# A DLRM tower on one core: dense columns by layout, layer 2 as samples x outputs, last layer on VectorE, Gram transposed from PSUM, 8 tables in block 1, layer 1 ahead of the Gram

**Profiler page.** The page is one execution under the profiler, slowest core; times in us unless marked ns, Lnnn a source line. Parts: engine busy times, 40 slices in busy tenths (PEclk is TensorE's granted clock), DMA queues, the critical chain, the costliest instruction groups (busy, mean ns, idle before and its releaser), DMA issues.

```text
span 400.8 us, 14744 instructions
## 1 busy us (share of the span) xinstructions
PE 348.9 (87%) x6528; PEld 334.6 (83%) x6528; DVE 268.0 (67%) x477; ACT 136.2 (34%) x291; POOL 249.7 (62%) x263
## 2 busy tenths in 40 slices
PE   0668645899798989999899989999999989999986
PEld 0558535799698989899889989898989979899986
DVE  4999449778393948768485939587676939490220
ACT  3244221233253234333352325223342325233442
POOL 5887777777767673777577774767477765710000
PEclk9999986999999999999999999999999999999998
DMA  7667553423243222423142323323232413200000
GB/s 234 212 187 248 150 163 80 108 70 96 58 106 87 73 79 59 105 68 96 49 113 76 93 64 84 88 79 79 61 110 61 105 52 93 79 20 0 0 0 2
DMA packets 20403, 35.95 MB, mean 90 GB/s; under 512 B 6589, under 2 KB 9277, under 8 KB 20380
## 3 DMA queue, kind: packets, MB, share of 16 engines
q1 hardware_dynamic: 12188, 18.86, 16.2%
q0 software_dynamic: 8192, 16.79, 15.7%
HBM read 35.62 MB, written 0.01 MB: 89 GB/s over the span
## 4 chain that ended last, share of the span: by engine, by line
PE 79%; DVE 11%; issue 3%; DMA 3%; ACT 2%; SPq 1%; DVEq 0%
PE lk L322 17%; PE lk L324 17%; PE gm L355 13%; PE mx L382 11%; DVE onehot L581 8%; PE mx L394 7%; PE tp L341 7%; PE mx L378 4%; DMA idb<-in_id_columns_dram 3%; DVE table_lo L563 3%; PE mx L402 2%; PE mx L371 2%; ACT eT L473 1%; ACT h2T L508 0%; DVE gram_i L596 0%
## 5 line engine op out<-in xcount | busy, mean ns | idle before, releaser
L298 POOL DMA_INDIRECT rows<-in_tbl_dram,ids_sb x256 | 248.9, 972 | 102.7 <-issue 73.9
L581 DVE TENSOR_SCALAR onehot<-idb,row_of 128x513 fp32r<-128x513 int32 x320 | 211.3, 739 | 39.9 <-PE lk L324 23.7
L322 PE MATMUL lk<-onehot,table_hi 128*128 128x256 f32 x640 | 162.1, 293 | 22.5 <-DVE table_lo L563 18.1
L324 PE MATMUL lk<-onehot,table_lo 128*128 128x256 f32 x640 | 156.9, 285 | 0.0
L322 PEld LDWEIGHTS lk<-onehot,table_hi 128*128 128x128 f32 x640 | 123.5, 193 | 23.2 <-issue 21.4
L324 PEld LDWEIGHTS lk<-onehot,table_lo 128*128 128x128 f32 x640 | 123.2, 192 | 0.0
L355 PE MATMUL gm<-eT 128*27 128x27 f32 x4096 | 54.8, 194 | 19.3 <-issue 8.1
L355 PEld LDWEIGHTS gm<-eT 128*27 128x27 f32 x4096 | 45.3, 105 | 29.7 <-issue 27.1
L588 DVE COPY gram_sb<-gm 128x432 f32<-128x432 f32 x16 | 14.4, 900 | 78.4 <-PE gm L355 78.4
L481 ACT ACTIVATE eT<-tp 128x512 f32<-128x512 f32 (+1 forms) x80 | 46.0, 596 | 60.9 <-PE tp L341 60.8
L382 PE MATMUL mx<-featsT,weights 117*128 117x128 f32 x384 | 56.1, 284 | 0.5 <-issue 0.3
(11 more groups left out here) (29 smaller groups left out, 121.4 us busy)
## 6 DMA issues: line engine op xcount, KB each, us to landing
idb<-in_id_columns_dram SPq DMA_DIRECT2D x40, 258.0 KB, 3.4
weights<-in_tbl_dram SPq DMA_DIRECT2D x10, 512.0 KB, 3.7
rows<-in_tbl_dram,ids_sb POOLq DMA_INDIRECT x256
dense_sb<-in_r_dense_features_dram SPq DMA_DIRECT2D x16, 64.0 KB, 2.0
weights<-in_W_top_dram SPq DMA_DIRECT2D x1, 702.0 KB
weights<-in_W_top_dram SPq DMA_DIRECT2D x1, 512.0 KB, 6.7
gram_i<-in_W_top_dram SPq DMA_DIRECT2D x1, 256.0 KB, 4.0
weights<-in_W_top_dram SPq DMA_DIRECT2D x1, 256.0 KB, 2.7
```

Source lines behind the costliest of these rows:

```text
L298: pool.indirect_dma_start(rows[t % T][:, x - NM, :], None, tables[f], bass.IndirectOffsetOnAxis(ids_sb[:, t, f:f + 1], 0)).then_inc(rows_i ...
L322: pe.matmul(lk[q % 2][:, h, :], table_hi[:, j, c, :], onehot[u][:, c, BS * h:BS * h + BS], start=(c == 0), stop=False)
L324: last_mm = pe.matmul(lk[q % 2][:, h, :], table_lo[:, j, c, :], onehot[u][:, c, BS * h:BS * h + BS], start=False, stop=(c == VC - 1))
L581: dve.tensor_scalar(onehot[u][:, c, 0:IDP * IDW], idb[n % 2][:, :, 0:IDW], row_of[:, c:c + 1], None, ALU.is_equal).then_inc(onehot_ok, 1)
```

**Starting point.**

| | before |
|---|---|
| median of 3 runs | 403.0 us |
| profiled execution, its own time | 402.9 us |
| its span in the profile | 400.8 us |
| TensorE matmul (PE) busy | 348.9 us, 87% |
| VectorE (DVE) busy | 268.0 us, 67% |
| ScalarE (ACT) busy | 136.2 us, 34% |
| GpSimd (POOL) busy | 249.7 us, 62% |
| chain that ended last, by engine | PE 79%, DVE 11%, issue 3%, DMA 3%, ACT 2% |

**Task.**

```python
# B = 2048 samples, F = 26 tables, D = 128; ids [2048, 26]; tables of 1000 to 125000 rows
e = jnp.stack([tbl_f[ids[:, f]] for f in range(26)], axis=1)        # [B, 26, 128]
sd = jnp.einsum('bfd,bd->bf', e, dense)                             # dense: [B, 128]
ss = jnp.einsum('bfd,bgd->bfg', e, e)
z = jnp.concatenate([dense, sd, ss[:, iu, ju]], axis=1)             # iu, ju: upper triangle, 325 pairs
h = jnp.concatenate([z, dense], axis=1)                             # [B, 607]
h = jnp.maximum(h @ W_top1 + b_top1, 0.0)                           # 607 -> 512
h = jnp.maximum(h @ W_top2 + b_top2, 0.0)                           # 512 -> 256
y = h @ W_top3                                                      # 256 -> 1
```

**Modification.**

- The dense features are laid out as columns on the host, so that a DMA writes `dT` directly; ScalarE copies them to `eT` (`dense_out`), and the turn of the dense rows is gone.
- Layer 2 has the hidden activations as the stationary operand and the weights as the moving one: 4 matmuls of 256 columns in place of 8 of 128, and its output is samples x outputs.
- Bias, ReLU and the last layer are two VectorE instructions on that output (`last_layer`); `layer3`, `h2_out` and `y_of_psum` are gone.
- The two copies of the Gram to SBUF are gone; VectorE transposes it straight from PSUM.
- The first block looks up 8 tables, and gathers the other two of the ten for its two tiles; tables 8 and 9 of the ten are loaded for the second block on.
- In a later block, layer 1 of the last block's tile b stands before the Gram of tile a.
- The one-hot pairs are made in another order, and TensorE waits for a whole pair; the small weights are loaded at the start.

```diff
-                sp.dma_start(dense_sb[:, t % T, :], dense_t[:, t, :]).then_inc(dense_in[t % T], 16)
+                    sp.wait_ge(mx_filled, mx_at["h1b", t - T] + 1)
+                sp.dma_start(dT[:, t % T, :], dense_columns[t]).then_inc(dense_in[t % T], 16)
...
+            raw_slot_free(sp, 7)
             sp.dma_start(w1s, W_top1[0:D, :]).then_inc(w1s_in, 16)
             sp.dma_start(w1, W_top1[D:D + Z, :].rearrange("(k p) n -> p k n", p=ZK)).then_inc(w1_in, 16)
+            load_table(9)
             load_ids(1, 0)
+            load_ids(1, 1)
+            raw_slot_free(sp, 9)
+            sp.dma_start(w2, W_top2.rearrange("(k p) n -> p k n", p=P)).then_inc(w2_in, 16)
...
+            def layer2(t):
+                pe.wait_ge(mx_copied, OUT * t + 2)
+                for k in range(M1):
+                    if k == 2:
+                        pe.wait_ge(mx_copied, OUT * t + 3)
+                    last_mm = pe.matmul(mx[1][:, 0:M2, :].rearrange("p m b -> p (m b)"), h1T[:, k, :], w2[:, k, :],
+                                        start=(k == 0), stop=(k == M1 - 1))
+                last_mm.then_inc(mx_filled, 1)
...
+            def later_block(s):
                 for j in range(NM):
+                    if j % 2 == 0:
+                        wait_lookup(s, j // 2, False)
+                    look_up(j, range(VC))
                     if j == 1:
-                        turn_feats(s - 1, 1, 10 * s - 5, 1)
-                gram(s, 0, False)
-                layer1(1, 0, 10 * s - 4, 0, 10 * s - 5)
-                layer1(1, 1, 10 * s - 3, 1, 10 * s - 5)
-                turn(s, 1, 0, False)
-                turn(s, 1, 1, False)
-                layer2(10 * s - 2, 0, 10 * s - 4)
-                turn(s, 1, 2, False)
-                turn_feats(s, 0, 10 * s - 1, 1)
-                layer3(10 * s, 0, 10 * s - 2)
-                turn(s, 1, 3, False)
-                layer1(0, 0, 10 * s + 1, 1, 10 * s - 1)
-                turn(s, 1, 4, False)
-                layer1(0, 1, 10 * s + 2, 0, 10 * s - 1)
-                gram(s, 1, False)
-                layer2(10 * s + 3, 1, 10 * s + 1)
+                        turn_feats(T * s - 1, 1)
+                    if j in (3, 5, 7, 9):
+                        later_turn(s, 0, (j - 3) // 2)
+                layer1(T * s - 1, 1)
+                gram(T * s, 0, T * FILLS * s + T + FILLS, PAIRS * s + PAIRS - 1)
+                later_turn(s, 1, 0)
+                later_turn(s, 1, 1)
+                layer2(T * s - 1)
+                later_turn(s, 1, 2)
+                turn_feats(T * s, 0)
+                later_turn(s, 1, 3)
+                layer1(T * s, 0)
+                gram(T * s + 1, 1, T * FILLS * s + T + 2 * FILLS, PAIRS * s + PAIRS - 1)
+                layer2(T * s)
...
+            def features(t):
+                dve.wait_ge(gram_done, t + 1)
                 dve.transpose(gram_i[:, :, :].rearrange("p g f -> p (g f)"),
-                              gram_sb[:, :, :].rearrange("p g i -> p (g i)")).then_inc(gram_turned, 1)
-
-            def feats_out(t):
+                              gm[:, :, 0:ITEMS].rearrange("p i f -> p f i")).then_inc(gram_turned, 1)
...
+            def last_layer(t):
+                i = mx_at["h2", t]
+                dve.wait_ge(mx_filled, i + 1)
+                if t > 0:
+                    dve.wait_ge(y_ok, t)
+                dve.tensor_tensor(h2[:, :], mx[i % 2][:, 0:M2, :].rearrange("p m b -> p (m b)"), b2[:, :],
+                                  ALU.add).then_inc(h2_taken, 1)
+                dve.wait_ge(h2_taken, t + 1)
+                dve.scalar_tensor_tensor(h2[:, :], h2[:, :], 0.0, w3[:, :], ALU.max, ALU.mult,
+                                         accum_out=y_sb[:, t:t + 1]).then_inc(y_ok, 1)
...
             dve.wait_ge(row_of_ok, 1)
+            for q in range(PAIRS0):
+                compare_ids(0, q)
                 table_low(2 * q)
                 table_low(2 * q + 1)
+            table_low(8)
             compare_ids(1, 2)
+            features(0)
+            table_low(9)
             dve.wait_ge(w1s_in, 16)
             dve.wait_ge(w1d_in, 16)
             dve.tensor_tensor(w1s, w1s, w1d, ALU.add).then_inc(w1s_ok, 1)
+            compare_ids(1, 0)
+            compare_ids(1, 1)
+            dve.wait_ge(last_in, 32)
+            for s in range(1, S):
+                a, last_b = T * s, T * s - 1
+                features(last_b)
+                last_layer(a - T)
+                compare_ids(s, 3)
+                compare_ids(s, 4)
+                if s + 1 < S:
+                    compare_ids(s + 1, 2)
+                    compare_ids(s + 1, 0)
+                features(a)
+                last_layer(last_b)
                 if s + 1 < S:
                     compare_ids(s + 1, 1)
```

More of the change, by code:

```diff
@@ L42, in feature_rows, with dlrm_tower_kernel @@
     return rows
-def dlrm_tower_kernel(nc, dense, ids, id_columns, tables, W_top1, b_top1, W_top2, b_top2, W_top3, y):
+def dlrm_tower_kernel(nc, dense_columns, ids, id_columns, tables, W_top1, b_top1, W_top2, b_top2, W_top3, y):
     fp32 = mybir.dt.float32
@@ L52, in dlrm_tower_kernel @@
     P = 128
-    B, D = dense.shape
+    N, D, _ = dense_columns.shape
     F = len(tables)
@@ L73, in dlrm_tower_kernel @@
     NM = len(LOOKED)
-    PAIRS = NM // 2
+    NM0 = 8
+    PAIRS, PAIRS0 = NM // 2, NM0 // 2
     RAW = 3
+    RAW_AT = (0, 1, 2, 0, 1, 2, 0, 1, 2, 2)
+    RAW_COUNT = [RAW_AT[:j + 1].count(RAW_AT[j]) for j in range(NM)]
     order = slot_order(F)
-    assert NM % 2 == 0 and ITEMS == 27
+    assert PAIRS == 5 and PAIRS0 == 4 and ITEMS == 27
     Z = F * (F + 1) // 2
@@ L84, in dlrm_tower_kernel, with fills_of, fills_before, pairs_before @@
     assert M1 == 4 and M2 == 2
[L87 to L100, removed]
+    QUADS = [list(range(x, min(x + QUAD, F))) for x in range(NM, F, QUAD)] + [list(range(NM0, NM))]
+    FILLS = len(QUADS) - 1
+    EXTRA = FILLS
+    assert FILLS == 4
+    def fills_of(t):
+        return ([EXTRA] if t < T else []) + list(range(FILLS))
+    def fills_before(t, k):
+        return sum(len(fills_of(u)) for u in range(t)) + fills_of(t).index(k)
+    def pairs_before(s):
+        return PAIRS0 + PAIRS * (s - 1) if s > 0 else 0
+    pair_order = [(0, q) for q in range(PAIRS0)]
+    MADE = (2, 0, 1, 3, 4)
     for s in range(1, S):
-        pair_order += [(s, 2), (s, 0), (s, 1), (s, 3), (s, 4)]
+        pair_order += [(s, q) for q in MADE]
     pair_at = {what: i for i, what in enumerate(pair_order)}
[L104 to L118, removed]
+    assert all(pair_at[s, q] == pairs_before(s) + MADE.index(q) for s in range(1, S) for q in range(PAIRS))
+    MX = ("feats", "h1a", "h1b", "h2")
+    mx_at = {(what, t): len(MX) * t + i for t in range(N) for i, what in enumerate(MX)}
+    OUT = len(MX) - 1
     ctx = ExitStack()
@@ L132, in dlrm_tower_kernel @@
         idb = [sb(f"idb{j}", [P, IDP, IDW + 1], int32) for j in range(2)]
-        rows = [sb(f"rows{j}", [P, F - NM, D]) for j in range(T)]
-        dense_sb = sb("dense_sb", [P, T, D])
+        rows = [sb(f"rows{j}", [P, F - NM0, D]) for j in range(T)]
         eT = sb("eT", [P, BS, PITCH])
@@ L155, in dlrm_tower_kernel @@
         tp = [pb(f"tp{j}", [P, QUAD, P]) for j in range(2)]
-        gm = [pb(f"gm{j}", [P, HALF, SLOT]) for j in range(2)]
+        gm = pb("gm", [P, GT, SLOT])
         mx = [pb(f"mx{j}", [P, 4, P]) for j in range(2)]
@@ L166, in dlrm_tower_kernel @@
         w1_in = sem("w1_in")
-        rest_in = sem("rest_in")
+        b1_in = sem("b1_in")
+        w2_in = sem("w2_in")
+        last_in = sem("last_in")
         y_out = sem("y_out")
-        rows_in = [[sem(f"rows_in{j}_{k}") for k in range(FILLS)] for j in range(T)]
+        rows_in = [[sem(f"rows_in{j}_{k}") for k in range(FILLS + 1)] for j in range(T)]
         pool_steps = sem("pool_steps")
@@ L190, in dlrm_tower_kernel @@
         mx_copied = sem("mx_copied")
+        h2_taken = sem("h2_taken")
+        y_ok = sem("y_ok")
         W1S, W2 = ZC * N1, (ZC + 1) * N1
@@ L197, in dlrm_tower_kernel, with raw_slot_free @@
         w2 = weights[:, W2:W2 + M1 * N2].rearrange("p (k n) -> p k n", k=M1)
-        w1d = gram_i[:, :, :].rearrange("p f i -> p (f i)")[:, 0:N1]
+        w1d = h1T[:, :, :].rearrange("p m b -> p (m b)")
         def raw_table(j):
-            return weights[:, VC * D * (j % RAW):VC * D * (j % RAW) + VC * D]
+            return weights[:, VC * D * RAW_AT[j]:VC * D * RAW_AT[j] + VC * D]
+        def raw_slot_free(eng, j):
+            eng.wait_ge(hi_ok, j + 1)
+            eng.wait_ge(lo_ok, j + 1)
         block = ctx.enter_context(nc.Block())
@@ L209, in _ @@
             ids_t = ids.rearrange("(p n) f -> p n f", n=N)
-            dense_t = dense.rearrange("(p n) d -> p n d", n=N)
-            raw_t = [tables[f].rearrange("(p c) d -> p (c d)", c=VC) for f in LOOKED[:NM]]
+            raw_t = [tables[f].rearrange("(p c) d -> p (c d)", c=VC) for f in LOOKED]
             def load_ids(s, q):
@@ L243, in _ @@
```

(224 more changed lines are left out.)

169 lines of the change are left out of this document (57 added, 112 removed).

**Predicted.** TensorE was taken as the limit from 78.6 us on, VectorE as leading most of the first block. Savings of 17 us (seven blocks), 15.5 (first block) and 0.8 (end) summed to 33 us, so 369.7 us, range 362 to 380.

**After the run.** The kernel now needs 1.6% more time.

The changed kernel took 409.1 us (median of 4 runs, 408.77 to 410.57), the kernel before beside it 402.9 us: a ratio of 1.016, with a 95% interval from 1.014 to 1.019. It is slower. The profiled execution has a span of 406.8 us, against 400.8 us before.

The account below looks back on a forecast made before the run.

Parts of the forecast that it names:

- 2.4 us a block, 17 us in seven: Later blocks: work and waits leaving TensorE's order shorten each of seven blocks by 2.4 us, 17 us together.
- The strongest way to slower: Later blocks: late one-hots for the last two pairs stall TensorE some 5 us each, about 405 us; slower had chance 0.03.
- the 5.6 us of waits for the last copy of looked-up rows: Before the Gram of tile a, over seven blocks: hidden behind layer 1, 0.8 us a block.
- The first block was forecast 15.5 us shorter: First block ends near 63 us, not 78.6: eight tables bring the last split 7.5 us earlier, 8 us of waiting go.
- the load of ids: First block: an 8.09 us load behind the weights holds the Gram's copy until 61.66 us; loading ids earlier removes the wait.
- The end was forecast 0.8 us shorter: End of the kernel, after the blocks: without layer 3 it gives 0.8 us.

**Why the prediction was wrong.**

**The cause of the slower time.** The changed kernel loads TensorE's code again in every second pass of its loop, which costs 35 us of a span of 406.8 us. Its loop was moved, by a first block with 82 fewer TensorE instructions in the records, to a place where that is needed. With 100 instructions of dummy work (25 small matmuls) ahead of the first block, and nothing else changed, the kernel took 375.1 us in place of 409.1, and the 16 KB code packets fell from 39 to 13, the number of the kernel before. With 256 such instructions (64 matmuls) it took 409.5 us with 40 packets; and the kernel before, moved by 132 instructions, took 459.0 us in its one run in place of 404.0, with 67 packets. So the comparison of before and after is one of a well laid loop with a badly laid one. With both laid well, the change is worth 7% (0.933, interval 0.925 to 0.941).

**The step that failed** was the one that summed the loop as seven blocks that each get shorter, "2.4 us a block, 17 us in seven". Three of the seven passes got 7.4 to 11.5 us longer. The step took what the kernel before showed, code that stays loaded from the second pass on, for a property of the loop. It was one of the loop's place. The strongest way to slower that the prediction named, one-hot matrices that come late and cost 5 us in each of seven blocks, would have given about 405 us. That is near the 409.1 measured, but by another mechanism. The trace of the changed kernel has no wait of TensorE for VectorE in the loop; what there is, is "issue", 17.3 us at the lookups and 12.2 us at the Grams from 77 us on.

**What a badly laid pass costs.** It costs 10 to 13.5 us in the changed kernel, and 7 to 11.5 us in the kernel before. In the third pass of the changed kernel TensorE stands for 4.09 us at the jump back and, two matmul instructions later, for 2.21 us; it stands again inside the two Grams, for 2.1 us together. The granted clock falls to half within the first stand, for 6.8 us, and once more for 3.4 us later (mean 0.90 in this pass, 1.00 in the second), so a matmul instruction of a lookup takes 0.41 us in place of 0.28.

**Pass by pass, where the code stays loaded, the forecast held.** Of the loop's passes 2 to 6 the mean went from 44.3 us to 41.8 us in the kernel with 25 dummy matmuls, 2.5 us a pass where 2.4 was forecast. Its parts show too: the 5.6 us of waits for the last copy of looked-up rows are gone, and with them the matmuls of layer 3. VectorE is no limit: in a pass of 41.6 us it is busy 31.09 us, and the transpose straight from PSUM takes 1.08 us, as the one from SBUF did. Which part gives how much wasn't tried one by one.

**The first block was forecast 15.5 us shorter and came 12.2 us shorter** (78.6 to 66.4 us in the kernel with 25 dummy matmuls, 67.5 in the changed one). The mechanism was right: the load of ids that had held up the Gram is off the path. The size was off in two places. The first Gram's transpose began 13.7 us earlier (at 48.8 us in place of 62.5), after a Gram that ran from 42.3 us on with one "issue" stand of 2.6 us in it; and from there to the end of the block it took 17.6 us, where it had taken 16.1.

**The first pass of the loop was forecast 2.4 us shorter and didn't show it**: 46.7 us in the changed kernel and 47.9 us with 25 dummy matmuls, against 46.3 before. In that pass the code is loaded in all of them, and its length varies with the place: with 64 dummy matmuls it was 44.7 us.

**The end was forecast 0.8 us shorter and came 3.9 us shorter**: from the end of the last tile a's layer 2 to the end of the span it was 13.4 us before, and is 9.5 us. Between the two last layers 2 the chain before went through the copies of layer 2's output (0.63 us) and layer 3 (0.58 us) before it turned the features, and its layer 1 ran slowly at first (1.45 us for six matmul instructions that take 0.68 later), at half the granted clock from 390.0 to 393.4 us. That stretch had its full clock in the kernel with 25 dummy matmuls; the forecast had no term for it.

All of that without the repeated loading gives 371.6 us of span and 375.1 us of time, 28.9 us less than the kernel before beside it; 33 us were forecast. In the spans the first block gave 3.3 us less than forecast, the loop 3.9 us less (13.1 in place of 17) and the end 3.1 us more. So the terms of the schedule were off by 4 us in all, with some luck, as the end made up for part of the rest; the term that was missing was 35 us.

**How code comes to TensorE.** The Trainium skill, "Runtime: NRT & Kernel Launch", section "Instruction fetch mechanics", states that TensorE's instruction memory holds 2048 instructions, refilled in blocks of 16 KiB or 256 instructions, and that a taken branch to a block that isn't held stalls until it is fetched. The trace agrees with the block (packets of 16 KB, and a shift by 256 instructions that leaves all as it was) and with the stall (4.09 us). By the page's figures, as an estimate: a pass executes 1,621 instructions by the records, 6.3 blocks, which lie over 7 or 8 of them, and with one block fetched ahead 8 are held and 9 are not. The traces bear this out as far as they go: a badly laid pass has nine or ten packets in the records. No run shows directly how many blocks are held, and the estimate doesn't say why the changed kernel loads in every second pass only. The same section of the Trainium skill also says that a taken branch forces a fetch when its target isn't in the current window of two pages; here the loop, well laid, is run for six passes with no code packet, so for TensorE the measurement decides against that.

**What to carry to other kernels.**

A long loop on TensorE (1,621 and 1,683 instructions a pass in these two kernels) can have a cost that depends on where it begins; any edit ahead of it, even one that removes work, can turn that on or off, and here it was worth 35 us in one kernel and 55 in the other. It can also hide what an edit is worth: here a gain of 29 us showed as a loss of 6. So compare the packets of the instruction queue of both pages before any reasoning on the schedule: if they differ, shift the loop by a hundred cheap instructions and compare again. The signs in a trace are equal passes of unequal length, "issue" at the head of the loop, and a fall of the granted clock after it.

**What the runs showed of the hardware.**

- The same loop, moved by instructions that do nothing, took 41.6 us or 52.1 us a pass; by 256 instructions the pattern repeated.
- TensorE's granted clock fell to half while TensorE stood for its code, and was full again after 6.8 us, part of which it worked (159.2 to 166.0 us in the changed kernel).
- The loading has more than one pattern: the changed kernel loads in every second pass (39 packets), the kernel before, moved by 132 instructions, in every pass from the second on (67 packets). Why they differ stays open.
- Semaphore increments on TensorE's queue followed each other at some 0.15 us (256 of them put off the first lookup to 40.4 us); 256 instructions as 64 small float32 matmuls put it off by nothing that can be seen (12.9 us), since TensorE was waiting for the first table.
- VectorE's transpose of 128 x 864 float32 took 1.08 us from PSUM with a stride of 32 elements, the same as from SBUF laid out in order.
